# Graph attention with residual and layer norm: moving the projection of the first two output tiles behind the last sums

## What was changed

On TensorE `residual(0)` and `project(0)` move from ahead of `values(LASTM)` to behind `turn_o(2)`, and `turn_back(2)` moves ahead of the residuals of parts 1 and 2. On VectorE the moments of part 0, its reciprocal and its offset move behind the last two normalisations. On ScalarE the copy of the last sum and the two copies of the turned-back parts move ahead of the deviation and the output of part 0. The instructions themselves, their buffers and their semaphores are the same.

```diff
@@ ScalarE @@
+            copy_o(LASTM)
+            copy_back(1)
+            copy_back(2)
             deviation(0)
-            copy_o(LASTM)
             act.wait_ge(rstd_ready, 1)
             act.wait_ge(off_ready, 1)
             for i in PARTS[0]:
                 nc.scalar.activation(y_sb[:, i, :], out_of(i), ACT.Identity, bias=mean_off[:, i, :],
                                      scale=rstd[:, i, :]).then_inc(y_ready[0], 1)
-            copy_back(1)
-            copy_back(2)
             deviation(1)
             deviation(2)
@@ VectorE @@
             copy_o(6)
+            normalise(1)
+            normalise(2)
             moments(0)
             invert_deviation(0)
             dve.wait_ge(rstd_ready, 1)
             nc.vector.scalar_tensor_tensor(mean_off[:], mean_var[:, 0:2, 0:1], -1.0, rstd[:, 0:2, :], ALU.mult,
                                            ALU.mult).then_inc(off_ready, 1)
-            normalise(1)
-            normalise(2)
             moments(1)
             moments(2)
             invert_deviation(1)
@@ TensorE @@
             values(6)
-            residual(0)
-            project(0)
             values(LASTM)
             turn_o(1)
             turn_o(2)
+            residual(0)
+            project(0)
             turn_back(1)
+            turn_back(2)
             residual(1)
             residual(2)
-            turn_back(2)
             project(1)
             project(2)
```

## The computation

```python
q = (x @ Wq.T + bq).reshape(512, 8, 16)
msg = h_neigh[None, :, :] + E[adj]                    # E has two rows, adj is 0 or 1
k = (msg @ Wk.T + bk).reshape(512, 512, 8, 16)
v = (msg @ Wv.T + bv).reshape(512, 512, 8, 16)
scores = einsum('bhd,bnhd->bhn', q, k) / sqrt(16)
attn = softmax(where(adj == 0, -1e9, scores), axis=-1), with 0 where adj == 0
out = einsum('bhn,bnhd->bhd', attn, v).reshape(512, 128) @ Wo.T + bo
result = layernorm(x + out)                           # over 128 features, eps 1e-5
```

## Where the time went without the edit

| | before |
|---|---|
| time, median of 3 runs | 51.04 us (50.74 to 52.28) |
| time of the profiled execution | 50.5 us |
| span of its instructions | 48.7 us |
| TensorE busy | 43.7 us, 90% of the span |
| VectorE busy | 33.5 us, 69% |
| ScalarE busy | 31.6 us, 65% |
| GpSimd busy | 24.7 us, 51% |

### Its profile

How to read it: one execution, slowest core, us unless ns; L and a number is a source line. 1 busy time by engine, 2 the same in 40 slices (tenths; PEclk the granted TensorE clock), 3 DMA queues, 4 the chain that set the end, 5 groups by cost and what they waited for, 6 DMA issues and landing times.

```text
span 48.7 us, 1777 instructions
## 1 busy us (share of the span) xinstructions
PE 43.7 (90%) x684; PEld 32.7 (67%) x684; DVE 33.5 (69%) x116; ACT 31.6 (65%) x64; POOL 24.7 (51%) x27
## 2 busy tenths in 40 slices
PE   0999999999999999999999999999999999989100
PEld 0338859555868498699699697797858778847000
DVE  2604168979706998969989959999812994692930
ACT  0009635832444998969959949959459999484400
POOL 4800000069037495896966947939999991000000
PEclk9999999999999999999999999999999999999975
DMA  0499998996000011110010110110000000002111
GB/s 0 84 360 288 337 376 175 270 386 243 15 13 0 0 7 1 1 1 14 0 1 0 1 8 13 1 1 13 0 0 0 13 0 0 0 0 64 43 54 54
DMA packets 6231, 3.46 MB, mean 71 GB/s; under 512 B 3152, under 2 KB 5840, under 8 KB 6224
## 3 DMA queue, kind: packets, MB, share of 16 engines
q1 hardware_dynamic: 5360, 2.50, 19.0%
q10 hardware_dynamic: 864, 0.85, 6.4%
HBM read 3.08 MB, written 0.26 MB: 69 GB/s over the span
## 4 chain that ended last, share of the span: by engine, by line
PE 85%; DVE 7%; ACT 1%; issue 1%
PE ps_s L607 22%; PE ps_u L534 16%; PE ps_u L627 11%; PE ps_s L531 5%; PE ps_s L528 5%; PE ps_u L525 5%; PE ps_s L627 4%; PE ps_s L591 4%; PE ps_s L720 2%; DVE y_sb L483 2%; DVE stats L471 2%; PE ps_u L563 2%; PE ps_u L653 1%; PE ps_u L658 1%; PE ps_u L641 1%
## 5 line engine op out<-in xcount | busy, mean ns | idle before, releaser
L420 DVE CUSTOM_DVE_ANT_0 masked<-ps_u,mask_max 128x512 bf16<-128x512 f32 x32 | 20.4, 687 | 4.3 <-issue 2.0
L262 POOL TENSOR_TENSOR probs<-probs,adj_t_sb 128x512 int32<-128x512 int32 x16 | 20.0, 1273 | 4.9 <-ACT probs L296 4.9
L534 PE MATMUL ps_u<-k_sb,q_sb 32*128 32x512 f32 (+1 forms) x80 | 16.2, 532 | 0.0
L296 ACT ACTIVATE probs<-ps_s 128x512 f32<-128x512 f32 x23 | 12.2, 598 | 4.0 <-PE ps_s L607 3.9
L607 PE MATMUL ps_s<-q_sb,k_sb 32*128 32x128 f32 x160 | 9.9, 281 | 0.0
L607 PEld LDWEIGHTS ps_s<-q_sb,k_sb 32*128 32x128 f32 x160 | 8.7, 186 | 0.2 <-issue 0.2
L534 PEld LDWEIGHTS ps_u<-k_sb,q_sb 32*128 32x128 f32 x80 | 5.9, 184 | 2.8 <-issue 2.1
L246 POOL TENSOR_SCALAR mask_t<-adj_t_sb 128x512 bf16<-128x512 int32 x1 | 1.9, 1928 | 7.9 <-DMA adj_t_sb<-adj_t 7.9
L627 PE MATMUL ps_u<-probs,v_ones 128*32 128x128 f32 x160 | 5.4, 276 | 0.0
L607 PE MATMUL ps_s<-qs,k_sb 32*128 32x128 f32 x72 | 5.2, 279 | 0.0
L607 PEld LDWEIGHTS ps_s<-qs,k_sb 32*128 32x128 f32 x72 | 4.6, 186 | 0.4 <-DVE qs L432 0.4
(11 more groups left out here) (89 smaller groups left out, 54.8 us busy)
## 6 DMA issues: line engine op xcount, KB each, us to landing
adj_t_sb<-adj_t SPq DMA_DIRECT2D x2, 512.0 KB, 8.6
adj_sb<-adj SPq DMA_DIRECT2D x3, 256.0 KB, 8.2
q_sb<-peak SPq DMA_DIRECT2D x20, 0.5 KB, 2.0
kin_sb<-kin ACTq DMA_DIRECT2D x1, 194.0 KB, 2.9
qin_sb<-qin ACTq DMA_DIRECT2D x1, 192.0 KB, 5.5
qin_sb<-qin SPq DMA_DIRECT2D x1, 129.5 KB, 2.7
kin_sb<-kin SPq DMA_DIRECT2D x1, 128.0 KB, 3.1
kin_sb<-kin ACTq DMA_DIRECT2D x1, 128.0 KB, 3.3
```

The lines of the kernel that those rows point to most:

```text
L262: nc.gpsimd.tensor_tensor(p, p, adj_t_sb[:, :, tile(m // 2)], ALU.mult).then_inc(pool_masked, 1)
L296: nc.scalar.activation(to, s, ACT.Exp, scale=SCALE).then_inc(exped, 1)
L420: nc.vector.tensor_tensor_reduce(masked[:, g, :], bank_of(m, g)[:], mask_max[:, m // 2, :], 1.0, FLOOR, ALU.add, ALU.max, to).then_inc(uni ...
L534: return nc.tensor.matmul(bank_of(m, g)[:, cols], q_sb[strip(g), m % 2, tile(m // 2)], k_sb[strip(g), m % 2, cols], start=True, stop=True)
```

## Forecast, written ahead of the run

The prediction took the end to be bound by a chain hopping between TensorE, VectorE and ScalarE, not any engine's total work. A last output about 0.35 us later gave 51.04 + 0.35 = 51.4 us, expected between 50.8 and 52.0 us.

## Measured

The edit cost 1.0% of the run time.

| | before | after |
|---|---|---|
| time, median (measured together) | 50.82 us | 51.26 us |
| ratio after / before | | 1.010 (95% interval 1.006 to 1.015) |
| time of the profiled execution | 50.5 us | 51.26 us |
| span | 48.7 us | 49.5 us |
| TensorE, VectorE, ScalarE, GpSimd busy | 43.7, 33.5, 31.6, 24.7 us | 43.0, 33.5, 31.2, 24.8 us |

The medians are of all executions, the ratios and their intervals of the fast ones alone, since some executions of either kernel take over 1.5% longer than its others.

What follows compares the result with a forecast made beforehand.

Steps and rivals of the forecast that it cites:

- The last sum was to start about 0.9 us earlier: TensorE: with the block moved away, the sum waits only for GpSimd's last multiply and starts near 40.45 us, not 41.36.
- The projection block of tiles 0 and 1 was to begin near 42.15: TensorE: residual and projection of tiles 0 and 1 begin behind the last turn, in place of 40.27 us.
- Their outputs were to end near 45.7: ScalarE: outputs of tiles 0 and 1 end 3.53 us after their block's first load, as before, so near 45.7 us.
- About half of the won time was to reach the projection of tile 2: TensorE: tile 2's turn back waits behind the moved block, so only about half of 0.9 us reaches its projection.
- Its moments were then to wait on VectorE for the offset of tiles 0 and 1: VectorE: tile 2's moments stand behind the offset of tiles 0 and 1; no separate size given.
- The deviation of tile 2 was to start 0.48 us later than before: ScalarE: it stands behind the two outputs of tiles 0 and 1, starting about 45.68 in place of 45.20 us.
- 0.13 us was to come back: Between tile 2's deviation and its reciprocal: tile 3's moments no longer stand there, returning about 0.13 us.
- The last output was to end 0.35 us later: End of the kernel: the last output ends about 0.35 us behind its earlier 46.74 us.
- The last store was to follow as before: End of the kernel: the last store follows the last output as before, adding no time.
- The strongest way to come out slower by more: Stores: tiles 0 and 1's, issued 1.9 us later, holds the last, giving 52.3 us; slower by over 2%: chance 0.16.
- The forecast of +0.35 us: Whole kernel: the last output's delay of about 0.35 us was added in full to the time.
- the 51.04 us from which the forecast started: Whole kernel: the time before the change, 51.04 us, to which 0.35 us was added.

## Afterwards

### Why the prediction was right

Main cause: the change starts the last sum 0.85 us earlier, but it makes the finishing of tiles 0 and 1 (moments, deviation, reciprocal, offset, two outputs) so late that tiles 2 and 3 wait behind it on VectorE and ScalarE. That wait costs the last output 0.71 us, measured by leaving that finishing out (zeros were stored in its place). Counted from the start of the sum of macro 6, the last step ahead of which no engine's order differs, the last output ended 7.48 us later before the change, 7.75 with it, and 7.04 with it and the finishing of tiles 0 and 1 left out. So with no such finishing 0.44 us of the 0.85 reached the end, and the wait turned that into a loss of 0.27. The time was 1.010 of the time before with the change, and 0.992 with that finishing left out besides.

Point by point, with the times of the changed kernel moved by the 0.49 us by which its whole tail stood later in the profile:

- The last sum was to start about 0.9 us earlier, when GpSimd's last multiply ends; it started 0.85 us earlier and waited for GpSimd.
- The projection block of tiles 0 and 1 was to begin near 42.15; it began at 42.14. Their outputs were to end near 45.7; they ended at 45.68.
- About half of the won time was to reach the projection of tile 2; its load came at 43.77 in place of 44.13, 0.36 us earlier. Its moments were then to wait on VectorE for the offset of tiles 0 and 1: they started at 44.69, right behind it, in place of 44.66.
- The deviation of tile 2 was to start 0.48 us later than before, behind the two outputs. It started 0.37 us later, at 45.57: in the profile it starts 0.1 us ahead of the end of the second output.
- Of that, 0.13 us was to come back, since tile 3's moments no longer stand between this deviation and its reciprocal. It did: from the one to the other it took 0.32 us in place of 0.45.
- The last output was to end 0.35 us later; it ended 0.27 us later. This is the term that was mis-sized, by the 0.1 us by which the deviation came earlier than thought.
- The last store was to follow as before. It did: 2.0 us from the last output to the end in both.
- The strongest way to come out slower by more, the late store of tiles 0 and 1 running into the others, did not occur in the changed kernel: its issue ended at 46.59, and the next began at 47.02. It became real only in a run with tiles 2 and 3 put first on VectorE and ScalarE, where the outputs of all tiles came at about the same moment; there it held the last store about 0.8 us.

The forecast of +0.35 us stands against +0.44 us by the medians and +0.53 us by the ratio (0.0104 x 50.82; interval 0.32 to 0.74). The tail accounts for about 0.27 us: in two profiles of the changed kernel the last output ended 7.75 and 7.74 us behind the start of the sum of macro 6, in place of 7.48, and about 2.0 us passed from there to the end in all three. The remainder of about 0.2 to 0.3 us stays open. The start of that sum varies between executions of one and the same kernel (39.12 and 39.75 us), which can hide or imitate such a difference; no order of instructions differs ahead of it. In the six experiments too the time by the ratio lies 0.1 to 0.3 us above what their tails give against the one profile of the kernel before, most of them within the width of their intervals; whether the tail of that one profile is short, or these kernels run later ahead of it, is not shown.

That the time of 51.4 us came so close to the measured 51.26 is in part luck: the 51.04 us from which the forecast started was 0.22 us above the 50.82 measured together with the changed kernel, and that made up for an increase put 0.1 to 0.2 us too small.

That the two other engines' orders are the costly part is shown by moving them alone: 51.78 us, 1.021 of before, with the last output 0.72 us later. That the end follows the finishing of tiles 0 and 1 is shown by moving both turns back ahead of the block of projections: this finishing came 0.95 us later than with the change, the last output 0.95 us later too, and the kernel took 51.94 us, 1.028 of before. That TensorE's block of projections does not set the end by holding tile 2's projection up is shown by leaving the finishing out with TensorE's order untouched: the last output then ended 0.44 us earlier than before. The move on TensorE alone was not tried: with the old order on ScalarE the copy of the last sum would wait for the deviation of tiles 0 and 1, which would itself wait for that copy.

Two further orders did not collect the won time. With tiles 2 and 3 put first on VectorE and ScalarE the last output ended 0.52 us earlier than with the change, and the kernel still took 51.59 us, 1.016 of before: all three stores then became ready at once, and the last one stood about 0.8 us behind the issue of the other two. With that order and the first store issued by ScalarE the kernel took 51.03 us, 1.010 of before. Before the change the finishing of tiles 0 and 1 held the last sum up by 0.85 us on TensorE, through its projection, but on VectorE and ScalarE it just fitted in. In the trace the offset ends at 42.90, where the first reciprocal of the last tiles starts at 42.84, and the two outputs end at 43.80, where the copy of tile 2's turned-back part starts.

### What to carry to other kernels

Work that is moved out of the way of a late stage carries all its followers with it: follow its chain on every engine to its last instruction, and see whether that instruction now stands ahead of one on the path to the end. Such a sum can be done from rows of the profile, as durations from the first instruction of the block to each of its followers, shifted by the new start. And when several outputs become ready together, the issues of their stores on one engine form a queue of their own (here 1.41 us for three).

### What the runs showed of the hardware

Issuing one store on SyncE took 0.33 to 0.47 us, and three that were ready together took 1.41 us until the last was issued, against 1.5 to 1.9 us from issue to landing. The Trainium skill, "DMA: Bandwidth & Descriptors", section "Issuing engines are not separate DMA queues", says that starting transfers from several engines saves only the sequencer's time to start them, usually small beside the transfer itself. Here that time was not small: it held the last store about 0.8 us, and with one store issued by ScalarE 2.5 us passed from the last output to the end in place of 2.9, in one profile of each. The time of the two kernels was 1.010 and 1.016 of the time before, with intervals that overlap. The same section says that transfers from different engines share the same DMA engines; in the one profile with stores from two engines at once, the last 64 KB landed after 2.1 us in place of 1.5 (1.6 with all three issued close together by SyncE), which agrees.
